# A five-layer graph network: constants of VectorE's two-tensor operations in PSUM, a unit's fetch on ScalarE, one bank for the window sums

## What was changed

The iota row (`IOTA`, `PIOTA`) and the two constant rows (`CROW`, `GROW`) are copied into a PSUM bank, `CONST`, and VectorE's operations read them there. That bank is freed by using one bank `PAG` for the sums instead of two; a sum now waits for the add of the super just before it, and the rare further windows of a super (`far_super`) come after the stage of a unit. The transposed one-hot becomes a two-tensor operation with an operand in PSUM. `fetch`, which copies a unit's sums and old rows into working tiles and clears the sums, moves from VectorE to ScalarE. In pass 0 the exponential goes to PSUM.

```diff
-        PAG = [pb("PAG0", [P, 512]), pb("PAG1", [P, 512])]
+        PAG = pb("PAG", [P, 512])
+        CONST = pb("CONST", [P, 512])
+        IOTA_P = CONST[:, 0:WIN]
+        PIOTA_P = CONST[:, WIN:WIN + 1]
+        CROW_P = CONST[:, P:P + H]
+        GROW_P = CONST[:, 2 * P:2 * P + H]
...
+            def fetch(p, u, m):                       # ScalarE; the one on VectorE is taken out
+                copy(Z[0:m, :], AGG[0:m, bass.ds(u * UNIT, UNIT)])
+                if p in (2, 3):
+                    copy(IU[0:HALF, :], INV[0:HALF, bass.ds(u * 2, 2)])
+                last = copy(XU[0:HALF, :, :] if p else XU[0:HALF, :, 0:D],
+                            X[0:HALF, bass.ds(u * 2, 2), :] if p else X[0:HALF, bass.ds(u * 2, 2), 0:D])
+                last.then_inc(staged[p], 1)
+                act.wait_ge(staged[p], u + 1)
+                act.sem_inc(act_go, 1)
+                copy(AGG[:, bass.ds(u * UNIT, UNIT)], ZERO[:, :]).then_inc(cleared[p], 1)
...
-                    nc.scalar.activation(NEG[:, :], NEG[:, :], ACT.Exp).then_inc(l0_exp, 1)
+                    act.wait_ge(l0_pos, u + 1)
+                    nc.scalar.activation(NA[:, 0:2 * UNIT], NEG[:, :], ACT.Exp).then_inc(l0_exp, 1)
...
+                        if h == 0:                    # ScalarE's turn
+                            act.wait_ge(added, i * SLOTS + (SUPERS * p + 2))
+                            act.sem_inc(act_go, 1)
...
             def one_hot(b, d):
-                return nc.vector.tensor_tensor(OH[:, b, :, :], IOTA[:, 0:WIN].unsqueeze(1).to_broadcast([P, GROUP, WIN]),
+                return nc.vector.tensor_tensor(OH[:, b, :, :], IOTA_P.unsqueeze(1).to_broadcast([P, GROUP, WIN]),
                                                d.unsqueeze(2).to_broadcast([P, GROUP, WIN]), ALU.is_equal)
...
-                nc.vector.tensor_scalar(MIXT[0:WIN, b, :], DROW[:, b, :], FIRSTP[0:WIN, bass.ds(t, 1)], None,
-                                        ALU.is_equal).then_inc(hotT_ready, 1)
+                nc.vector.scalar_tensor_tensor(MIXT[0:WIN, b, :], DROW[:, b, :], FIRST[0:WIN, bass.ds(t, 1)],
+                                               PIOTA_P[0:WIN, :].to_broadcast([WIN, SUPER]),
+                                               ALU.subtract, ALU.is_equal).then_inc(hotT_ready, 1)
...
-                nc.vector.tensor_tensor(rows_, rows_, CROW[:, :].unsqueeze(1).to_broadcast([P, GROUP, H]), ALU.add)\
+                nc.vector.tensor_tensor(rows_, rows_, CROW_P.unsqueeze(1).to_broadcast([P, GROUP, H]), ALU.add)\
...
-                        far_super(p, i * SLOTS + h, h, m)
                         one_hot((h + 1) % 2, targets(i * SLOTS + (h + 1))).then_inc(onehot_ready, 1)
                         if p == 1:
                             more_hot_T(i * SLOTS + (h + 1), (h + 1) % 2)
-                        if h == 0:
-                            dve.wait_ge(added, i * SLOTS + (SUPERS * p + 2))
-                            dve.sem_inc(dve_go, 1)
                         stage_of_turn(dve, turn_units, node[p], h)
+                        far_super(p, i * SLOTS + h, h, m)
...
-                    last = mm(PAG[h % 2][0:m, 0:WIN], msg[:, j, 0:m], OH[:, h % 2, j, :], j == 0, j == GROUP - 1)
+                    last = mm(PAG[0:m, 0:WIN], msg[:, j, 0:m], OH[:, h % 2, j, :], j == 0, j == GROUP - 1)
...
-                pe.wait_ge(added, i * SLOTS + (SUPERS * p + h + 1))
+                pe.wait_ge(added, i * SLOTS + (SUPERS * p + h + 2))
```

More of the change, by code:

```diff
@@ L53 @@
 RMAX = bass.bass_isa.ReduceOp.max
-SPANS_READY, ROWS_READY, PREP_READY, TABLES_READY = 5, 31, 33, 35
+SPANS_READY, ROWS_READY, PREP_READY, TABLES_READY = 5, 33, 35, 38
 ROWS_OUT = 4 * 16
@@ L175, in gnn_kernel @@
         BC = sb("BC", [P, 3])
-        CROW = sb("CROW", [P, H])
         GROW = sb("GROW", [P, H])
@@ L423, in _, with copy @@
         def _(act):
+            def copy(dst, src_):
+                return nc.scalar.activation(dst, src_, ACT.Copy)
+            def fetch(p, u, m):
[8 more added lines that the diff above has]
+                copy(AGG[:, bass.ds(u * UNIT, UNIT)], ZERO[:, :]).then_inc(cleared[p], 1)
             def root(p, u, n=1, k=0):
@@ L439, in node0 @@
             def node0(u, stage):
+                if stage == 0:
+                    fetch(0, u, D + 1)
                 if stage == 1:
@@ L459, in node1 @@
             def node1(u, stage):
+                if stage == 0:
+                    fetch(1, u, H)
                 if stage == 1:
@@ L471, in node2 @@
             def node2(u, stage):
+                if stage == 0:
+                    fetch(2, u, D)
                 if stage == 1:
@@ L489, in node3 @@
                 if stage == 0:
+                    fetch(3, u, H)
                     nc.scalar.activation(HB, HT[:, bass.ds(u * UNIT, UNIT)], ACT.Relu,
@@ L516, in node4 @@
             def node4(u, stage):
+                if stage == 0:
+                    fetch(4, u, D)
                 if stage == 2:
@@ L538, in _ @@
             act.sem_inc(act_go, 1)
+            act.wait_ge(x_loaded, 16)
             for p in range(LAYERS):
+                if p and p != 3:
+                    act.wait_ge(x_kept[p - 1], UNITS)
                 if p == 2:
@@ L553, in _ @@
                             nc.scalar.activation(G[:, h, :, :], G[:, h, :, :], ACT.Relu).then_inc(bn_relu, 1)
+                        if h == 0:
+                            act.wait_ge(added, i * SLOTS + (SUPERS * p + 2))
+                            act.sem_inc(act_go, 1)
                         stage_of_turn(act, turn_units, node[p], h)
                 left = first_left(act)
+                act.wait_ge(added, SUPERS * (p + 1) + 2)
                 units(act, left, UNITS, node[p])
@@ L587, in _ @@
             link(nc.vector.tensor_scalar(IDENT[:, :], IOTA[:, :], PIOTA[:, 0:1], None, ALU.is_equal))
+            link(nc.vector.tensor_copy(IOTA_P, IOTA[:, 0:WIN]))
+            link(nc.vector.tensor_copy(PIOTA_P, PIOTA[:, :]))
             dve.wait_ge(spans_out, 1)
@@ L642, in _ @@
             dve.wait_ge(loaded, ALL_LOADED)
+            link(nc.vector.tensor_copy(GROW_P, GROW[:, :]))
             link(nc.vector.tensor_scalar(DI, SRC[:, 0:CHUNKS], float(R), None, ALU.mult))
@@ L658, in far_link, with add_window, add_super @@
                 dve.sem_inc(dve_go, 1)
-            def add_window(b, m, at):
+            def add_window(m, at):
                 dst = AGG[0:m, bass.ds(at, WIN)]
-                return nc.vector.tensor_tensor(dst, dst, PAG[b][0:m, 0:WIN], ALU.add)
-            def add_super(p, s, h, m):
-                b = h % 2
+                return nc.vector.tensor_tensor(dst, dst, PAG[0:m, 0:WIN], ALU.add)
+            def add_super(p, s, m):
                 w0 = dve.value_load(FIRST_I[0:1, bass.ds(s, 1)], min_val=0, max_val=N)
@@ L670, in add_super @@
                 dve.wait_ge(added, s + (SUPERS * p + 2))
-                add_window(b, m, w0).then_inc(added, 1)
+                add_window(m, w0).then_inc(added, 1)
             def far_super(p, s, h, m):
@@ L685, in far_super @@
                         dve.wait_ge(far_summed, dve.snap(far))
-                        far_link(add_window(b, m, within(w0 + it * WIN)))
+                        far_link(add_window(m, within(w0 + it * WIN)))
                     one_hot(b, targets(s)).then_inc(far_hot, 1)
@@ L728, in steps_of @@
                 return run, done
[L730 to L740, removed]
             def layer_norm(p, u, run, n=1, k=0):
@@ L775, in node0 @@
             def node0(u, stage):
-                if stage == 0:
-                    dve.wait_ge(x_loaded, 16)
-                    fetch(0, u, D + 1)
                 if stage == 1:
@@ L793, in node0 @@
                     dve.wait_ge(l0_exp, u + 1)
-                    nc.vector.scalar_tensor_tensor(NEG[:, :], NEG[:, :], -1.0, POS[:, :], ALU.add, ALU.add)\
+                    nc.vector.scalar_tensor_tensor(NEG[:, :], NA[:, 0:2 * UNIT], -1.0, POS[:, :], ALU.add, ALU.add)\
                       .then_inc(l0_elu, 1)
@@ L805, in node1 @@
             def node1(u, stage):
-                if stage == 0:
-                    fetch(1, u, H)
                 if stage == 3:
@@ L816, in node2 @@
             def node2(u, stage):
-                if stage == 0:
-                    fetch(2, u, D)
                 if stage == 2:
@@ L831, in node2 @@
                     nc.vector.tensor_tensor(GH[0:HALF, :, :], Y2[0:HALF, :, :],
-                                            GROW[0:HALF, :].unsqueeze(1).to_broadcast([HALF, 2, H]), ALU.mult)\
+                                            GROW_P[0:HALF, :].unsqueeze(1).to_broadcast([HALF, 2, H]), ALU.mult)\
                       .then_inc(h_ready, 1)
@@ L841, in batch_norm @@
             def batch_norm():
-                dve.wait_ge(l2_stats, UNITS)
+                dve.wait_ge(l2_stats, UNITS + 1)
                 nc.vector.bn_aggr(BMV[:, :], BST[:, :, :].rearrange("p u c -> p (u c)")).then_inc(bn_step, 1)
@@ L865, in batch_norm @@
```

(21 more changed lines are left out.)

## What the kernel has to compute

```python
x = _layernorm(x + gin(x))      # segment_sum(x[src], dst), elu(.. @ W1 + b1) @ W2 + b2
x = _layernorm(x + mpnn(x))     # relu([x[src], x[dst], edge_attr] @ mW1 + mb1) @ mW2, segment_sum, update MLP
x = _layernorm(x + sage(x))     # mean of x[src], L2 norm, batch norm, relu, mean of h[src], + x, L2 norm
x = _layernorm(x + rgcn(x))     # per edge: x[src] @ weight[etype], segment_sum
```

## The kernel as it stood

| | |
|---|---|
| time, median of 3 runs | 12243.93 us (12224.72 to 12265.13) |
| the profiled execution's own time, and its span | 12229.32 us, 12227.5 us |
| GpSimd (POOL) busy | 7752.4 us, 63% of the span; 7,840 of its instructions are gathers |
| TensorE (PE) busy | 5115.3 us, 42%; weight loads 4167.9 us |
| VectorE (DVE) busy | 2782.9 us, 23%, 6,801 instructions |
| ScalarE (ACT) busy | 1095.5 us, 9%, 1,845 instructions |
| one-hot, L633 on VectorE | 941.6 us, 981 times, mean 960 ns |
| mean granted TensorE clock | 0.564 |

### Its profile

The page is one execution under the profiler, slowest core; times in us unless marked ns, Lnnn a source line. Parts: engine busy times, 40 slices in busy tenths (PEclk is TensorE's granted clock), DMA queues, the critical chain, the costliest instruction groups (busy, mean ns, idle before and its releaser), DMA issues. The chain is left out here.

```text
span 12227.5 us, 126725 instructions
## 1 busy us (share of the span) xinstructions
PE 5115.3 (42%) x23638; PEld 4167.9 (34%) x23639; DVE 2782.9 (23%) x6801; ACT 1095.5 (9%) x1845; POOL 7752.4 (63%) x7849
## 2 busy tenths in 40 slices
PE   3444444445444445533333333555555532222222
PEld 2333333344444444422222222444444422222222
DVE  2111122122222222211111112333333321111111
ACT  1111111100000000000000000111111100000000
POOL 6666666555555555466666666666667656666666
PEclk6555555566666666655555555555555555555555
DMA  2111111122222222211111111222222211111111
GB/s 61 28 29 28 29 28 28 33 66 69 66 67 66 65 66 67 60 25 25 25 25 25 25 25 33 68 67 68 66 68 66 66 39 24 24 24 24 24 24 24
DMA packets 542215, 532.95 MB, mean 44 GB/s; under 512 B 320026, under 2 KB 377412, under 8 KB 541400
## 3 DMA queue, kind: packets, MB, share of 16 engines
q0 software_dynamic: 250880, 360.16, 13.2%
q1 hardware_dynamic: 201329, 86.54, 2.9%
q10 hardware_dynamic: 89255, 80.01, 2.2%
HBM read 444.73 MB, written 77.29 MB: 43 GB/s over the span
## 5 line engine op out<-in xcount | busy, mean ns | idle before, releaser
L958 PE MATMUL PAG<-OH,G 128*64 128x96 f32 (+2 forms) x12544 | 2312.5, 372 | 2562.5 <-DVE OH L633 1148.2
L958 PEld LDWEIGHTS PAG<-OH,G 128*64 128x64 f32 (+2 forms) x12544 | 2086.3, 244 | 2811.7 <-issue 2793.7
L395 POOL DMA_INDIRECT G<-far_tab,IDXB x1568 | 1542.8, 984 | 1225.9 <-DVE HT L927 680.0
L395 POOL DMA_INDIRECT G<-h_tab,IDXB x1568 | 1591.4, 1015 | 778.6 <-issue 478.3
L395 POOL DMA_INDIRECT G<-x_tab,IDXB x1568 | 1541.7, 983 | 817.7 <-issue 525.6
L395 POOL DMA_INDIRECT G<-in_x,IDXB x1568 | 1541.6, 983 | 810.7 <-issue 466.3
L395 POOL DMA_INDIRECT G<-rel_tab,IDXB x1568 | 1532.6, 977 | 810.5 <-issue 527.6
L662 DVE TENSOR_TENSOR AGG<-AGG,PAG 64x96 f32 (+2 forms) x980 | 245.4, 250 | 4895.2 <-remote 3113.8
L633 DVE TENSOR_TENSOR OH<-IOTA,DREL 128x768 f32<-128x768 f32 x981 | 941.6, 960 | 1091.5 <-issue 1079.5
L958 PE MATMUL PH<-HT 128*128 128x128 f32 x3152 | 680.6, 364 | 1027.7 <-DVE HT L695 565.4
L958 PEld LDWEIGHTS PH<-HT 128*128 128x128 f32 x3152 | 584.3, 265 | 1113.6 <-issue 1113.1
(11 more groups left out here) (144 smaller groups left out, 4356.1 us busy)
## 6 DMA issues: line engine op xcount, KB each, us to landing
rel_tab<-STG ACTq DMA_DIRECT2D x100, 500.0 KB
HT<-dst_rows SPq DMA_DIRECT2D x198, 192.0 KB
HT<-in_efT SPq DMA_DIRECT2D x198, 128.0 KB
G<-in_x,IDXB POOLq DMA_INDIRECT x1568
G<-far_tab,IDXB POOLq DMA_INDIRECT x1568
G<-x_tab,IDXB POOLq DMA_INDIRECT x1568
G<-h_tab,IDXB POOLq DMA_INDIRECT x1568
G<-rel_tab,IDXB POOLq DMA_INDIRECT x1568
```

The costliest lines, as they stand in the source:

```text
L395: pool.indirect_dma_start(out=G[:, h, j, 0:tabs[p].shape[1]], out_offset=None, in_=tabs[p], in_offset=bass.IndirectOffsetOnAxis(ap=IDXB[:, ...
L958: return nc.tensor.matmul(dst, lhsT, rhs, start=start, stop=stop, skip_group_check=True)
```

## Forecast, written ahead of the run

It took GpSimd's gather issuing to set the pace: 200 us gained from 290 us of stretching, less 40 for the transposed one-hot and 20 for one bank, plus 30 from the fetch, gave minus 170: 12,070 us, range 11,850 to 12,330.

## On the chip

Run time went up by 2.8%.

The kernel after takes 12,582.34 us (median of 8 runs, 12,570.66 to 12,585.67), the kernel before 12,239.62 us in the same comparison (12,213.7 to 12,265.13): ratio 1.0278, 95% interval 1.0266 to 1.0290. It is slower by 343 us, and the forecast was 12,070. The profiled execution has a span of 12,575.8 us at a mean granted clock of 0.561.

The account below looks back on a forecast made before the run.

Parts of the forecast that it names:

- The stretching of gathers: GpSimd gathers held up by VectorE operations: about 300 us of busy time, of which 290 us were expected to go.
- the first one: Where the change acts, GpSimd sets the pace: 7,840 gathers, one every 1.25 us, 9.8 ms of the 12.24 ms.
- 70% of the saved time: Share of the 290 us taken off GpSimd's gathers that was counted to reach the kernel's end: 200 us.
- the waits of two passes: GpSimd's waits where a faster GpSimd only waits more: 283 us in the last layer, 680 us in the second.
- The transposed one-hot: On VectorE ahead of the second layer's mixing add: 775 ns to about 1.22 us, 87 us, of which 40 counted.
- The fetch on ScalarE: Moving the fetch to ScalarE shortens VectorE's turn: minus 30 us.
- One bank for the sums: Each window sum on TensorE waits for VectorE's add before it: 20 us lost.
- The slower end that the prediction feared: Single bank and awaited fetch add 2 us on 245 turns, gain lost in GpSimd's waits: 12,450 us; slower 0.20.

## Afterwards

### Why the prediction was wrong

**The stretching of gathers was read rightly.** The prediction took 300 us of GpSimd's busy time for gathers held up by VectorE's operations with both inputs in SBUF, and expected 290 of them to go. With one input in PSUM the mean gather of a pass, between 977 and 1015 ns before, is 946 to 948 ns, and GpSimd's busy time fell by 329 us. The operations themselves did not slow down: the shift took 1220 ns before and 1221 after.

The Trainium skill has the rule in "SBUF — State Buffer", section "SBUF: two separate sides": VectorE and GpSimd share a pair of SBUF ports under an exclusive lock, and a VectorE operation with two SBUF inputs holds off a GpSimd operation that reads SBUF. The trace agrees: a gather, which reads its row numbers from `IDXB` in SBUF, took 1.64 us instead of 0.95 when it began inside a one-hot, and after the change none of the means is above 948 ns. The trace also says when: in the kernel before, gathers that began 0.2 to 0.5 us after a one-hot took 1.2 to 1.6 us, and those that a one-hot began 0.2 to 0.9 us into took 0.94 to 0.96 us. The same page has fp32 copies on VectorE hold the lock too. The trace agrees for one copy of the fetch, the clearing of `AGG`: the 46 gathers that began well under it took 1197 ns on average. It does not for the copy that puts a unit's new rows back into `X`: 25 gathers that began well under that one took 946. The two pairs below, both of the kernel before, are a gather under the mixing add, with one input in PSUM, and one under that clearing:

```profile
4018.02 1.21 DVE L927 TENSOR_TENSOR HT<-PH,G 128x1024 f32<-128x1024 f32 x1
4018.53 0.94 POOL L395 DMA_INDIRECT G<-far_tab,IDXB  x1 [0.30 <-issue]
```

```profile
4016.99 0.35 DVE L739 TENSOR_SCALAR AGG<-ZERO 128x250 f32 x1
4017.02 1.20 POOL L395 DMA_INDIRECT G<-far_tab,IDXB  x1 [0.31 <-issue]
```

The old transposed one-hot, with a single tensor input, stretched gathers as well: with it back in the kernel after, the mean gather of pass 1 is 966 instead of 946 ns. So a small part of the 329 us is due to other operations than the prediction counted. The clearing alone is too little to see in the sum (46 gathers by 0.25 us, 12 us): with the fetch on ScalarE as the main change the gathers were busy for 7804 us against 7750.

**The step that failed is the first one: that GpSimd sets the pace, so that 70% of the saved time would reach the end.** None did: GpSimd's busy time fell by 329 us and the kernel became 343 us slower. With the constants alone in PSUM, GpSimd had 302 us less to do, and the kernel took 57 us more than before (12,550 against 12,493 on that chip). A GpSimd that is busy for 63% of the span and waits for 283 us in a pass looked like the bottleneck with some slack. The prediction named the waits of two passes, 963 us; in all five the gathers waited 1,900 us for something other than their own issuing, so there was a wait in every pass that could take up the gain. GpSimd waited for sums and mixing adds, and in between went as far ahead as its four slots let it.

**The main cause: the pace is set by VectorE, TensorE, ScalarE and SyncE, which crawl, one or another of them, while GpSimd issues long runs of gathers without a break.** In such stretches their instructions start about one per 0.7 us or slower, a product of sixteen matmuls takes 10 us where it takes 3.75 in one piece at the same granted clock of 0.50, and they catch up once GpSimd stops. The mean granted clock hardly differs (0.564 before, 0.561 after), so the clock does not explain the loss. With the others setting the pace, a shorter gather only lets GpSimd stop earlier and longer: its idle time went from 4443 to 5120 us, its busy time from 7750 to 7421. The test was a pause, two clearings of an unused tile of 0.86 us each, behind the eight gathers of each slot: it gave GpSimd 1,832 us more to do, and the kernel after became slower by 89 us only (12,668 against 12,579), with its longest pass shorter by 480 us and slow register instructions covering 107 us instead of 1,727. With nearly the same pause in the kernel before, GpSimd sets the pace in both, and there the change gains 313 us once the lengths of the pauses are made equal by subtraction (12,668 against 12,865 us, on two chips): the 290 us that the prediction had counted, in a kernel that would have fitted it.

**What then made it slower are the parts that lengthen the other engines' work.** The transposed one-hot was foreseen: 775 to 1276 ns, 0.50 instead of the estimated 0.44 us. Its price was mis-sized: 40 us of 87 were counted, and with it alone (and one bank, which cost nothing) the kernel took 145 us more. On a chip with slower pass 1, putting the old one back into the kernel after shortened that pass by 85 us and the whole by 35, so its price is not one number. The fetch on ScalarE was counted as a gain of 30 us; with it, the waits that belong to it, the exponential to PSUM and the later place of the further windows, and nothing else of the change, the kernel took 113 us more (12,360 against 12,247). Pass 1 is longer there by 128 us than in the trace of the kernel before, the others differ by at most 16. VectorE's busy time did fall, from 2782.9 to 2516.6 us; it was not what the turn waited for. That TensorE's next stage waits longer for a fetch behind ScalarE's other work is my reading; no run isolates it.

**One bank for the sums, counted at 20 us, cost nothing:** alone it gave a ratio of 1.0003 (0.9992 to 1.0013). TensorE shows 4,519 us of waits for VectorE's adds after the change, a large number that is not a cause; going back to two banks in three passes did not shorten those passes (2344, 2394 and 2371 us).

**The slower end that the prediction feared came half true.** It put 2 us on each of 245 turns for the single bank and the fetch on ScalarE, with all the gain going into GpSimd's waits, and gave 12,450 us. The gain did go there and the fetch did cost; the bank did not, and the transposed one-hot was not in it. Its sum does not come out either: 2 us on 245 turns are 490 us, which without any gain end at 12,730; 12,450 needs the gain of 290 us taken off.

What stays open: what makes the other engines crawl, and how half a microsecond on VectorE, 99 us in all, comes to cost 145. The traces show when the crawl happens and the pause shows that breaking up GpSimd's gathers nearly ends it, but no run tells whether the gathers' descriptors, their traffic or something else is behind it.

### What to carry to other kernels

An engine that is the busiest, and that heads the chain of waits, need not set the pace: look at what ends its waits in each turn of the loop, and test it by giving it more work of its own. If the time hardly rises, it does not set the pace. Test the other direction too, since added work can also change what the others do, as it did here: with 302 us less to do on GpSimd and hardly anything else changed, nothing was gained. The lengthening of the engines that it waits for, even by half a microsecond a super in one pass, can then cost its full price or more. A change that moves work around should be priced part by part, since here the part that did what it was meant to do (300 us off GpSimd) hid two that alone cost 145 and 113 us on one chip.

### What the runs showed of the hardware

In long unbroken runs of indirect DMAs of 128 rows, one every 1.25 us on GpSimd, instructions of the other engines started in steps of 0.70 to 0.71 us, register instructions as well as matmuls; GpSimd's own register instructions never did. Clearings of 1.7 us behind every eight gathers, which left 2.8 us between one gather's end and the next one's start, nearly ended that.

In the kernel before, 521 gathers that began well inside a one-hot with both inputs in SBUF took 1341 ns on average; 77 that began well inside the mixing add, with one input in PSUM, took 946.

The same kernel differs by 2% between chips (12,240 to 12,247 against 12,489 to 12,493 us). As far as the traces show it, this lies mostly in pass 1: 2769 us on a chip of the first kind, 2945 us on one of the second, there in the kernel with one bank, which takes the same time as before.
